# The order of the stages inside a section of a two-tile software pipeline, changed on TensorE, ScalarE, VectorE and GpSimd

## The diff under test

Only the four `body` functions change; no stage, buffer or semaphore does. SP's body stays.

| | before | after |
|---|---|---|
| PE, s = 0 | quant_t, scores(1), out_natural, inputs_t, hidden_t, out_t, down, gate_up(0), out_proj, project_qk, shifted_t(0), gate_up(1), shifted_t(1), scores(t+1, 0), values(1), values(0) | out_natural, quant_t, hidden_t, inputs_t, out_t, scores(1), gate_up(0), down, shifted_t(0), out_proj, gate_up(1), project_qk, shifted_t(1), scores(t+1, 0), values(1), values(0) |
| PE, s = 1 | quant_t, out_natural, scores(1), inputs_t, hidden_t, out_t, down, gate_up(0), out_proj, project_qk, shifted_t(0), gate_up(1), shifted_t(1), scores(t+1, 0), project_v, values(1), values(0) | scores(1), quant_t, out_natural, inputs_t, hidden_t, out_t, gate_up(0), down, shifted_t(0), out_proj, gate_up(1), project_qk, shifted_t(1), scores(t+1, 0), values(0), values(1), project_v |
| ACT | quant_t, inputs_t, hidden_t, out_t, shift, tanh(0), project_qk, exp(0), tanh(1), exp(1), [s = 1: project_v], values | quant_t, inputs_t, hidden_t (s = 0: these two swapped), out_t, tanh(0), shift, tanh(1), exp(0), project_qk, exp(1), values, [s = 1: project_v] |
| DVE, s = 0 | top(0), shift, out_natural, top(1), out_t, result, norm_stats, residual, gated(0), first_norm, row_scales, gated(1), hidden_scales | top(0), out_natural, norm_stats, shift, out_t, top(1), result, gated(0), residual, first_norm, gated(1), row_scales, hidden_scales |
| DVE, s = 1 | top(0), out_natural, top(1), out_t, result, shift, residual, gated(0), row_scales, gated(1), hidden_scales | top(1), out_natural, top(0), out_t, shift, result, gated(0), residual, gated(1), row_scales, hidden_scales |
| POOL, s = 0 | split_inputs, centre, quantise, first_norm, quantise_hidden, split_qk | split_inputs, centre, first_norm, quantise, quantise_hidden, split_qk |
| POOL, s = 1 | split_inputs, centre, quantise, add_bias, quantise_hidden, split_qk | split_inputs, centre, add_bias, quantise, quantise_hidden, split_qk |

The two lines of the diff after which the change is called, in PE's first half:

```diff
+                        if c.ffn:
+                            gate_up(c, 0)
+                        if c.down:
+                            down(c)
...
-                        if c.down:
-                            down(c)
-                        if c.ffn:
-                            gate_up(c, 0)
```

More of the change, by code:

```diff
@@ L630, in body @@
                         if c.attn:
+                            values(c, 0)
                             values(c, 1)
[L632 to L641, removed]
-                        if c.down:
[L643 to L646, removed]
-                            down(c)
[L648 to L661, removed]
                         if c.projects:
                             project_v(c)
-                        if c.attn:
-                            values(c, 1)
-                            values(c, 0)
                 walk(pe, body)
@@ L733, in body @@
                 def body(c):
[L734 to L747, removed]
@@ L876, in body @@
                             top(c, 0)
+                        if c.outp:
+                            out_natural(c)
+                        if c.norm:
+                            norm_stats(c)
+                        if c.attn:
                             shift(c)
                         if c.outp:
-                            out_natural(c)
+                            out_t(c)
+                        if c.attn:
+                            top(c, 1)
+                        if c.down:
+                            result(c)
+                        if c.ffn:
+                            gated(c, 0)
+                        if c.outp:
+                            residual(c)
+                        if c.norm:
+                            first_norm(c)
+                        if c.ffn:
+                            gated(c, 1)
+                        if c.outp:
+                            row_scales(c)
+                        if c.ffn:
+                            hidden_scales(c)
+                    else:
                         if c.attn:
@@ L882, in body @@
                         if c.outp:
+                            out_natural(c)
+                        if c.norm:
+                            norm_stats(c)
+                        if c.attn:
+                            top(c, 0)
+                        if c.outp:
                             out_t(c)
+                        if c.attn:
+                            shift(c)
                         if c.down:
                             result(c)
-                        if c.norm:
-                            norm_stats(c)
+                        if c.ffn:
+                            gated(c, 0)
                         if c.outp:
                             residual(c)
-                        if c.ffn:
-                            gated(c, 0)
                         if c.norm:
                             first_norm(c)
+                        if c.ffn:
+                            gated(c, 1)
                         if c.outp:
@@ L1022, in body @@
                             centre(c)
-                            quantise(c)
                         if c.projects:
                             add_bias(c)
+                        if c.outp:
+                            quantise(c)
+                        if c.norm:
+                            first_norm(c)
                         if c.ffn:
```

126 lines of the change are left out of this document (82 added, 44 removed).

## The computation

```
# x, ctx: (128, 128, 256) float32; 16 heads of 16; inner width 1024
q = layernorm(x) @ Wq.T + bq;  k = ctx @ Wk.T + bk;  v = ctx @ Wv.T + bv
a = softmax(causal(q k^T / 4)) v                      # per sequence and head
x = x + tanh(g_xattn) * (a @ Wo.T + bo)
u = act_quant(layernorm(x))                           # 8 bits, scale of each row
h = silu(u @ ternary(w_gate).T) * (u @ ternary(w_up).T)
x = x + tanh(g_ffn) * (act_quant(h) @ ternary(w_down).T)
```

## The kernel as it stood

| | |
|---|---|
| Median of 3 runs | 1917.84 us (1916.58 to 1918.06) |
| The profiled execution | 1916.38 us; its span 1914.7 us |
| PE busy | 1618.2 us, 85% of the span |
| DVE busy | 1568.8 us, 82% |
| ACT busy | 1193.0 us, 62% |
| POOL busy | 1130.4 us, 59% |
| Mean granted TensorE clock | 0.986 |
| Transfers | 158.25 MB, mean 83 GB/s |
| One pair of sections in the middle | 28.29 us |

### One profiled run, no edit

How to read it: one execution, slowest core, us unless ns; L and a number is a source line. 1 busy time by engine, 2 the same in 40 slices (tenths; PEclk the granted TensorE clock), 3 DMA queues, 4 the chain that set the end, 5 groups by cost and what they waited for, 6 DMA issues and landing times.

```text
span 1914.7 us, 45148 instructions
## 1 busy us (share of the span) xinstructions
PE 1618.2 (85%) x15430; PEld 1306.4 (68%) x15430; DVE 1568.8 (82%) x3481; ACT 1193.0 (62%) x2505; POOL 1130.4 (59%) x1745
## 2 busy tenths in 40 slices
PE   3688888888888888888888888888888888888874
PEld 2667767777776776777777776677677777677752
DVE  4388888888888888888888888888888888888884
ACT  2366666666666666666666666666666666666652
POOL 4556666656666566566665666656656666566621
PEclk9899999999999999999999999999999999999997
DMA  3322222222222322322222222232232222222200
GB/s 107 106 82 96 76 85 90 83 87 81 96 74 81 100 75 78 98 76 84 92 80 90 81 94 76 81 100 76 78 98 75 86 90 76 92 84 91 74 26 11
DMA packets 116595, 158.25 MB, mean 83 GB/s; under 512 B 14609, under 2 KB 66961, under 8 KB 116369
## 3 DMA queue, kind: packets, MB, share of 16 engines
q1 hardware_dynamic: 115088, 155.24, 24.6%
q10 hardware_dynamic: 1280, 0.14, 0.1%
HBM read 37.88 MB, written 16.78 MB: 29 GB/s over the span
## 4 chain that ended last, share of the span: by engine, by line
PE 48%; DVE 16%; issue 15%; ACT 15%; POOL 2%; POOLq 0%; ACTq 0%; DVEq 0%
PE psum L574 12%; PE psum L493 7%; PE psum L590 7%; ACT h_t L714 6%; PE psum L483 6%; PE psum L516 5%; PE psum L559 5%; DVE h L795 4%; DVE gu L791 4%; ACT prob_t L684 3%; PE psum L468 3%; DVE st L810 3%; DVE x L807 3%; PE psum L475 3%; ACT o_raw L720 2%
## 5 line engine op out<-in xcount | busy, mean ns | idle before, releaser
L768 DVE TENSOR_REDUCE row_max<-psum 128x8 f32<-128x1024 f32 x256 | 311.0, 1215 | 20.0 <-PE psum L475 19.5
L677 ACT ACTIVATE s_low<-psum,row_max 128x128 f32<-128x128 f32 x1024 | 279.6, 397 | 16.6 <-DVE row_max L768 16.5
L684 ACT ACTIVATE prob_t<-psum 128x1024 f32<-128x1024 f32 x256 | 262.3, 1025 | 32.0 <-PE psum L483 27.8
L483 PE MATMUL psum<-ident,s_low 128*128 128x128 f32 x2048 | 266.6, 274 | 0.2
L483 PEld LDWEIGHTS psum<-ident,s_low 128*128 128x128 f32 x2048 | 236.2, 142 | 24.9 <-DVE s_low L775 0.6
L971 POOL TENSOR_SCALAR hq<-h,sm 128x1024 f16<-128x1024 f32 x128 | 142.9, 1116 | 181.6 <-DVE sm L847 181.6
L791 DVE SCALAR_TENSOR_TENSOR gu<-th,psum 128x512 f32<-128x512 f32 x256 | 174.8, 683 | 84.3 <-ACT th L692 83.9
L692 ACT ACTIVATE th<-psum,sm 128x512 f32<-128x512 f32 x256 | 184.4, 720 | 80.5 <-PE psum L574 80.5
L951 POOL TENSOR_SCALAR xc<-x,ln 128x256 f32<-128x256 f32 x128 | 61.3, 479 | 282.9 <-DVE ln L816 282.9
L574 PE MATMUL psum<-wg_t,xq_t 128*128 128x512 f16 x512 | 154.9, 384 | 70.3 <-DVE h L795 70.3
L475 PE MATMUL psum<-k_stk,q_stk 128*128 128x256 f32 x1024 | 211.0, 328 | 0.0
(11 more groups left out here) (112 smaller groups left out, 3607.6 us busy)
## 6 DMA issues: line engine op xcount, KB each, us to landing
k_stk<-k_t SPq DMA_DIRECT2D x384, 128.0 KB, 2.3
q_stk<-q_t SPq DMA_DIRECT2D x192, 256.0 KB, 2.5
c_in<-in_ctx SPq DMA_DIRECT2D x64, 256.0 KB
x_in<-in_x SPq DMA_DIRECT2D x64, 256.0 KB
out<-y SPq DMA_DIRECT2D x128, 128.0 KB
g_nat<-in_L_ffn_w_gate SPq DMA_DIRECT2D x1, 1024.0 KB, 8.3
g_nat<-in_L_ffn_w_up SPq DMA_DIRECT2D x1, 1024.0 KB, 10.7
g_nat<-in_L_ffn_w_down SPq DMA_DIRECT2D x1, 1024.0 KB, 12.6
```

Of the source, the lines that this page charges most:

```text
L483: last = nc.tensor.transpose(S_B[half][:, n * P:(n + 1) * P], s_low[:, HPC * half + n, :], ident[:, :])
L677: last = nc.scalar.activation(s_low[:, HPC + n, :], S_B[1][:, n * P:(n + 1) * P], ACT.Identity, bias=row_max[:, HPC + n:HPC + n + 1])
L684: nc.scalar.activation(prob_t[:, HPC * half:HPC * (half + 1), :].rearrange("p h k -> p (h k)"), S_B[half], ACT.Exp).then_inc(p_ok[half], 1)
L768: nc.vector.tensor_reduce(out=row_max[:, HPC * half:HPC * (half + 1)], in_=S_B[half].rearrange("p (h k) -> p h k", k=P), axis=AX.X, op=ALU ...
```

## Forecast, written ahead of the run

A loop through ACT, PE and DVE was taken to set the pair's 28.29 us; laid out afresh it takes 27.26, less 0.15 for overlaps 27.1. 63 pairs x 1.19 = 75, so 1916.4 - 75 = 1841 us, range 1818 to 1884.

## Measured

Change in run time: -4.7%.

| | before | after |
|---|---|---|
| Median of 4 runs | 1917.93 us (1916.58 to 1918.06) | 1827.95 us (1826.77 to 1828.44) |
| Ratio | | 0.9531, 95% interval 0.9515 to 0.9548 |
| Span of the profiled execution | 1914.7 us | 1825.0 us |
| PE, DVE, ACT, POOL busy | 85, 82, 62, 59% | 90, 86, 64, 62% |
| Mean granted TensorE clock | 0.986 | 0.986 |

The account below looks back on a forecast made before the run.

Parts of the forecast that it names:

- The forecast's case: Whole kernel: the new orders shorten a pair from 28.29 to 27.1 us, giving 1841 us; chance 66 in 100.
- What bounds: One pair: a loop through ACT, PE and DVE sets its 28.29 us; no engine by itself is the bound.
- the allowance for whole lengths: Eight places at y, th, exp and k_f: the next instruction starts 0.02 to 0.04 sooner; 0.15 us a pair taken off.
- exp(1) as releaser of values in both halves: Sign of being right: PE's values wait for ACT's exp(1) in the first and the second half.
- low bound (b): Eight hand-overs run tight, giving 0.4 us and not 0.15: pair 26.85, time 1826, with pro- and epilogue 1818.
- The 8 us for pro- and epilogue: Start and end of the kernel: another 8 us gained, taking the low end from 1826 to 1818.
- Bound (a): DVE's 128x2 step in first_norm stalls under POOL, at most 0.97 us; costs 0 to 0.5 a pair, taken as 0.
- rival A: The stall spreads to DVE's 128x1 scale steps, 0.65 us a pair: pair 27.75, time 1882; chance 14 in 100.
- Rival B: DVE's front block, second half, becomes the bound: at 0.5 us a half 1904, at 0.6 no change; chance 10 in 100.
- Rival C: x_in lands late, DVE waits: slower from 2.8 us late, 1960 at 3.5; with the like 10 in 100.
- hq closes: Pair's end: hq for the next hidden transposes is ready at 28.00, that is 0.74 of the next pair.
- the rule that stood beside rival A: Trainium skill: VectorE's scalar instructions in a two-port mode and GpSimd shut each other out for a whole instruction.

Follow-up runs that it names:

- residual first: The changed kernel with residual put back ahead of gated(0) on DVE in both halves: 2303.2 us, ratio 1.2013.
- first_norm late: The changed kernel with first_norm put back behind quantise on POOL in the first half: 1895.4 us, ratio 0.9884.
- gated(0) alone: The kernel before with only gated(0) moved ahead of the residual on DVE in both halves: 2020.9 us, ratio 1.0537.
- both gated: The kernel before with gated(0) ahead of the residual and gated(1) ahead of row_scales on DVE: 2082.5 us, ratio 1.0851.
- ACT as before: The changed kernel with ACT's whole order put back as before, the other three engines as changed: 2468.8 us, ratio 1.2873.
- PE alone: The kernel before with PE's whole order as changed and nothing else: 2697.4 us, ratio 1.4062.
- the run above: The changed kernel with DVE's two 128x2 steps L892 and L893 written as four 128x1 steps: 1828.8 us, ratio 0.9532.

## Afterwards

### Why the prediction was right, point by point

The forecast's case came true, 13 us (0.7%) faster than its number. Its steps beside the trace, in us from the o_raw transposes at 1007.53:

| Step | forecast | measured |
|---|---|---|
| hidden_t (`hq` closes) | 0.73 | 0.71 |
| h_t, gate_up(0), down | 1.39, 2.96, 3.83 | 1.36, 3.01, 3.87 |
| y, gu, gate_up(1) | 4.91, 5.40, 6.85 | 4.95, 5.35, 6.80 |
| th(1), values | 7.92, 11.64 | 7.88, 11.33 |
| end of the first half | 12.65 | 12.34 |
| second half: x_f, gate_up(0), gate_up(1) | 15.00, 16.57, 20.46 | 14.82, 16.43, 20.22 |
| end of the pair | 27.26, taken as 27.1 | 26.90 |

- **What bounds** was right: up to `gate_up(1)` of the first half no step is off by more than 0.05. From `gate_up(0)` to `gate_up(1)` are 3.79 in both halves (forecast 3.89).
- **The mis-sized term** is the allowance for whole lengths: 0.15 a pair was taken, 0.36 was there, and 63 x 0.21 = 13 us is the miss. Most of it lies at one place: from th(1) to `values` the sum had 0.69 + 1.02 + 0.84 + 1.17 = 3.72, and the trace has 3.45 (1015.41 to 1018.86). Start to start, tanh to exp is 0.58, exp to exp 1.70 with `k_f` between. The other differences partly cancel: from `gate_up(0)` to `gate_up(1)` each half is 0.10 shorter (`gu` starts 0.40 and not 0.49 after `y`), and the end of the second half 0.12, since PE waits for nothing there; against that `gate_up(0)` comes 0.05 later in the first half and, counted from its start, 0.17 later in the second. Of the 0.17, 0.13 is there at `x_f`, where the prediction had put the wait for the copy `xq_t` at 0.21 without a row. So the low bound (b), 0.4 for eight places, came out nearly right, but partly by luck. The 8 us for pro- and epilogue in its time have no row; outside the 63 pairs the runs show 90 - 88 = 2.
- **exp(1) as releaser of values in both halves** held for the first half alone. In the second, `values(0)` goes first and PE shows no wait.
- **Bound (a) and rival A**: the stall came, at 0.25 and not up to 0.97, and cost nothing. It had been taken as nothing because centring is short; what made it nothing is that DVE would have waited for `th(1)` there (with 128x1 steps the time is 1828.8). For rival A, the 128x1 steps did not stall, even right under POOL's `xn`:

```profile
1017.43 1.08 POOL L969 TENSOR_SCALAR xn<-x_in,ln 128x256 f32<-128x256 f32 x2
...
1017.90 0.21 DVE L848 TENSOR_SCALAR sm<-sm,ln 128x1 f32<-128x1 f32 x1
```

- **Rival B** had the block's start right (13.75 forecast, 13.46 measured) and the margin nearly so: in the second half `y` waits only 0.18 for down. What it saw, no room, was true; the block was not longer than that (from its start to the end of `s_low` 4.73, where 4.75 were forecast).
- **Rival C** did not happen, by a margin that held: `x_in` was asked for at 1004.62 and read at 1008.80, 4.18 later, with no wait; one that is waited for takes 2.67. That leaves 1.5, where 1.6 were forecast. With `add_bias` put back it does happen.
- **hq closes** was right (0.73 forecast, 0.71 measured). Its sum has 1.41 for `gu` and `h` where its rows give 1.45 (1024.65 to 1026.10), which changes nothing.
- **Not seen in the prediction**: that a late hand-over can cost more than its length, by the clock. It did not matter for after, whose clock is that of before: 1.00 from 150 to 1500 us in both.

### What to carry to other kernels

In a pipeline of several queues in fixed order, lay out one period on paper, step by step from starts in the trace, and look at all queues together: here one swap on DVE alone made the kernel 5% slower, two 9%, PE's whole order alone 41%, and each part left out of the whole cost 32 to 641 us, against a gain of 90. When an instruction moves later in one queue, ask at once which other queue now waits idle and what it could do meanwhile; that is what POOL's two swaps are. Of two inputs let the consumer take the one that is ready first (18 us for swapping two lines).

### What the runs showed of the hardware

**The clock.** PE waited 2.76 before `gate_up(1)` in the run with the residual first, and the granted clock from 1001.99 to 1005.63 was 0.61; behind the same wait in the next half it was 1.00. `project_qk` took 2.47 at 0.61 and 1.76 in after. Estimates of the time at the lower level, 2 x (1 - clock) x span: before 54 us, after 51, first_norm late 106, gated(0) alone 117, both gated 149, ACT as before 340, PE alone 383, residual first 439. Half of what a run has above the 51 or 54 is the most that the clock can explain. What my sums lacked, from the number or the top of the range expected, it could cover for the residual first (194 against 173), ACT's order (145 against 139) and PE alone (164 against 97). It can't for gated(0) alone (32 against 86) and both gated (48 against 92), so there the waits cost more than in my sums. In no run is it shown how much of the excess was the clock. The mean of a whole run is a rough measure: after's four runs have 0.981 to 0.988 and take the same time within 1.7 us.

**VectorE beside GpSimd.** The 128x2 step L892 begins while POOL's `xc` runs and ends with it:

```profile
1015.64 0.48 POOL L976 TENSOR_SCALAR xc<-x,ln 128x256 f32<-128x256 f32 x1 [3.06 <-DVE ln L838]
1015.73 0.42 DVE L892 TENSOR_SCALAR ln<-mv 128x2 f32<-128x2 f32 x1
```

It ends at 1016.15, POOL's at 1016.12. The 128x1 forms took 142 to 155 ns under the same `xc` (L893 of the run above), and one with a factor read from a tile 212 to 215 ns in all 128 times, under POOL's `xn` too:

```profile
L848 DVE TENSOR_SCALAR sm<-sm,ln x128: 212/214/215, 89.9 to 1799.4; 128x1 f32<-128x1 f32 x128
```

The Trainium skill (VectorE: DVE Perf Modes, Mode 2×_2P — use both read ports for one tensor) asks, for the mode in which VectorE reads one tensor through both ports, for an outermost dimension other than one that is even, or odd and the same in input and output. A 128x2 operand has it; a 128x1 operand has no such dimension, so by my reading it doesn't enter the mode. By that reading the trace agrees for both forms, 0.42 and 0.14 to 0.15 under `xc`; read with that condition, the rule that stood beside rival A (SBUF — State Buffer) would not have spoken for it. The second 128x2 step, L893 of after, takes 0.15, but it starts 0.03 before POOL's next instruction; what it would do under one that already runs, no run shows.
